# A decoder layer with routed experts: three scatter-add accumulators, another order of VectorE in the experts' loop, and bias and slot rows as bfloat16 sums

**Trace summary.** The page is one execution under the profiler, slowest core; times in us unless marked ns, Lnnn a source line. Parts: engine busy times, 40 slices in busy tenths (PEclk is TensorE's granted clock), DMA queues, the critical chain, the costliest instruction groups (busy, mean ns, idle before and its releaser), DMA issues.

```text
span 1014.3 us, 16773 instructions
## 1 busy us (share of the span) xinstructions
PE 854.8 (84%) x3675; PEld 586.7 (58%) x3676; DVE 519.4 (51%) x2603; ACT 295.8 (29%) x763; POOL 533.9 (53%) x511
## 2 busy tenths in 40 slices
PE   5878989997999598578659998899898988999980
PEld 2543566555655465346437766566676666776760
DVE  0243975697579759874614434333333333344435
ACT  1322232113221221101124433343344333343433
POOL 1420085477637773853726645454554554665653
PEclk9978998999899699787769999998899999999995
DMA  9439712241213118611436788887878788787767
GB/s 242 122 93 272 213 32 73 86 152 43 73 68 136 41 49 297 214 60 46 138 111 117 142 193 204 184 171 161 184 156 196 161 163 199 133 159 169 126 93 248
DMA packets 105376, 145.05 MB, mean 143 GB/s; under 512 B 14161, under 2 KB 84794, under 8 KB 105146
## 3 DMA queue, kind: packets, MB, share of 16 engines
q1 hardware_dynamic: 73817, 98.16, 33.4%
q0 software_dynamic: 30944, 45.96, 24.3%
q10 hardware_dynamic: 576, 0.52, 0.2%
HBM read 81.84 MB, written 62.76 MB: 143 GB/s over the span
## 4 chain that ended last, share of the span: by engine, by line
DMA 31%; PE 24%; issue 19%; POOL 13%; DVE 10%; ACT 1%; POOLq 1%; SPq 0%; ACTq 0%; DVEq 0%
DMA acc<-ye,tw 30%; POOL expert_rows L1744 8%; PE bank L881 4%; PE bank L673 4%; PE bank L558 3%; DVE p L1279 2%; PE bank L901 2%; POOL p L1735 2%; PE bank L700 2%; PE bank L665 1%; PE bank L615 1%; PE bank L689 1%; POOL acc L1791 1%; DVE cl L1322 1%; PE bank L894 1%
## 5 line engine op out<-in xcount | busy, mean ns | idle before, releaser
L1791 POOL DMA_INDIRECT acc<-ye,tw x164 | 254.9, 1554 | 217.4 <-DMA acc<-ye,tw 90.4
L881 PE MATMUL bank<-wgu,xgT 128*128 x672 | 225.6, 481 | 0.0
L1744 POOL DMA_INDIRECT expert_rows<-stg,slot x128 | 125.3, 979 | 101.7 <-DVE slot L1396 63.4
L881 PEld LDWEIGHTS bank<-wgu,xgT 128*128 128x128 f32 x672 | 126.5, 199 | 59.9 <-issue 7.7
L901 PE MATMUL bank<-wd,hT 88*128 x656 | 155.2, 379 | 0.0
L1592 DVE COPY tw<-twn 128x2 f32<-128x2 f32 x164 | 28.5, 175 | 207.7 <-DMA acc<-ye,tw 193.1
L901 PEld LDWEIGHTS bank<-wd,hT 88*128 88x128 f32 x656 | 118.2, 190 | 12.8
L1279 DVE CUSTOM_DVE_ANT_0 p<-bank,dj 128x128 f32<-128x128 f32 x512 | 109.8, 287 | 7.5 <-PE bank L644 4.7
L1153 ACT ACTIVATE sg<-bank 128x176 f32<-128x176 f32 x166 | 52.6, 317 | 205.7 <-PE bank L881 205.7
L1160 ACT ACTIVATE ye<-bank,tw 128x256 f32<-128x256 f32 x164 | 77.6, 473 | 78.8 <-PE bank L901 60.8
L1586 DVE COPY hT<-bank 88x256 f32<-88x256 f32 x166 | 62.6, 415 | 69.5 <-PE bank L894 69.5
(11 more groups left out here) (232 smaller groups left out, 1081.6 us busy)
## 6 DMA issues: line engine op xcount, KB each, us to landing
xg<-expert_rows SPq DMA_DIRECT2D x170, 160.5 KB, 2.7
wgu<-in_wgu SPq DMA_DIRECT2D x48, 352.0 KB
expert_rows<-pad SPq DMA_DIRECT2D x1, 10272.0 KB, 44.4
wd<-in_wd SPq DMA_DIRECT2D x48, 176.0 KB
wgu<-in_wgu SPq DMA_DIRECT2D x1, 5632.0 KB
key_table<-kcs SPq DMA_DIRECT2D x12, 256.0 KB
wd<-in_wd SPq DMA_DIRECT2D x1, 2816.0 KB
acc<-ye,tw POOLq DMA_INDIRECT x164, 4.5
```

What stands on the lines that cost most here:

```text
L881: last = mm(bank[u % 2][:, 0:2 * I_R], xgT[u][:, k, :], wgu[:, place[u], k, :].rearrange("p o i -> p (o i)"), start=(k == 0), stop=(k == K ...
L1744: g.indirect_dma_start(rows, bass.IndirectOffsetOnAxis(ap=slot[:, t, i:i + 1], axis=0), stg[:, t, :], None).then_inc(disp, 16)
L1791: g.indirect_dma_start(acc[u % 2], bass.IndirectOffsetOnAxis(ap=tw[u][:, 0:1].bitcast(I32), axis=0), ye[u][:], None, compute_op=ALU.add).t ...
```

**Timings so far.**

| | us |
|---|---|
| median of 3 runs | 1014.18 |
| lowest and highest | 1012.28, 1021.03 |
| the profiled execution's own time | 1016.19 |
| its span in the profile | 1014.3 |
| TensorE busy in the span | 854.8 (84%) |
| VectorE busy | 519.4 (51%) |
| ScalarE busy | 295.8 (29%) |
| GpSimd busy | 533.9 (53%) |
| scatter-adds | 164, the first issued at 531.7, the last at 984.9 |
| scatter-add, issue to landing | 3.7 / 4.5 / 7.6 (min / median / max) |
| mean granted TensorE clock | 0.916 of full speed |

**Task.**

```python
x = layernorm(x + linear_attention(x))         # gates = sigmoid(x @ Wg + bg): bg is the bias row
x = layernorm(x + cross_attention(x, ctx, seg))
# experts: E = 64, the best TOP_K = 8 of each token, hidden width I = 176
expert_out = vmap(lambda g, u, d: (silu(x @ g.T) * (x @ u.T)) @ d.T)(Wg, Wu, Wd)
routed = einsum('eth,te->th', expert_out, rw)  # rw: the weights of the chosen experts, 0 elsewhere
x = layernorm(x + routed + shared_mlp(x))
```

**Modification.** The scatter-adds go to three accumulators in turn. They lie in one DRAM tensor, and VectorE adds the accumulator's offset (`base`, one column per block) to the row numbers. GpSimd waits for the scatter-add of three blocks ago. In the loop, VectorE forms hh of blocks 2 and 3 ahead of the hand-over of blocks 0 and 1, and hT ahead of the next take; likewise for the other pair. A third accumulator is zeroed, and read and added at the end. The bias row of the gates and the slot row of the ranks enter their sums as three bfloat16 rows (at partitions 0, 32 and 64) whose sum is exact, multiplied by bfloat16 ones, where a float32 row of ones times the float32 row was.

```diff
+NACC = 3
+RA = B * S + P
+SPLIT = 2 * 32 + 1
-        acc = [dram(f"acc{i}", (B * S + P, C)) for i in range(2)]
+        acc_all = dram("acc", (NACC * RA, C))
+        acc = [acc_all[i * RA:(i + 1) * RA, :] for i in range(NACC)]
 # SyncE: zeros
-            sp.dma_start(acc[1][0:B * S, :].rearrange("(t p) c -> p t c", p=P),
-                         zero[:, 0:C].unsqueeze(1).broadcast_to([P, B * NT, C])).then_inc(st_pad, 16)
+            for i in range(1, NACC):
+                sp.dma_start(acc[i][0:B * S, :].rearrange("(t p) c -> p t c", p=P),
+                             zero[:, 0:C].unsqueeze(1).broadcast_to([P, B * NT, C])).then_inc(st_pad, 16)
 # SyncE: the end
-                for dst, src in ((fa[b], acc[0]), (fb[b], acc[1])):
+                for dst, src in ((fa[b], acc[0]), (fb[b], acc[1]), (fc[b], acc[2])):
 # TensorE: bias, and in ranks()
-                        last = mm(bk[:, 0:C], ones_row[:], bg_row[:], start=False, stop=True)
+                        if t == 0:
+                            pe.wait_ge(sm["dv_parts"], 5 + CREDIT)
+                        last = mm(bk[:, 0:C], ones_b[0:SPLIT, :], bg_parts[:], start=False, stop=True)
-                    mm(own, ones_row[:], slot0[:], start=True, stop=False)
+                    mm(own, ones_b[0:SPLIT, :], slot0_parts[:], start=True, stop=False)
 # VectorE: the parts
+            def split(parts, row, width, before):
+                lo = split_lo[:, :, 0:width]
+                v.tensor_copy(parts[0:1, :], row[:]).then_inc(sm["dv_parts"], 1)
...
+                v.tensor_tensor(lo[:, 0], row[:], parts[0:1, :], ALU.subtract).then_inc(sm["dv_parts"], 1)
...
+                v.tensor_copy(parts[32:33, :], lo[:, 0])
+                v.tensor_copy(split_hi[:, 0:width], lo[:, 0]).then_inc(sm["dv_parts"], 1)
...
+                v.tensor_tensor(lo[:, 1], lo[:, 0], split_hi[:, 0:width], ALU.subtract).then_inc(sm["dv_parts"], 1)
...
+                v.tensor_copy(parts[64:65, :], lo[:, 1]).then_inc(sm["dv_parts"], 1)
 # VectorE: take()
-                    v.tensor_copy(twn[u][:, 0:1].bitcast(I32), xg[u][:, C:C + 1].bitcast(I32))
+                    v.tensor_tensor(twn[u][:, 0:1].bitcast(I32), xg[u][:, C:C + 1].bitcast(I32), base[:, bass.ds(q + u, 1)], ALU.add)
 # VectorE: the loop
             gated_hidden((0, 1), 0)
+            hidden_T((0, 1), 0)
             take((2, 3), 0, row)
-            hidden_T((0, 1), 0)
             with dve.Fori(0, quads) as q:
+                gated_hidden((2, 3), q)
                 row = step_row(dve, "step", q + 1, 2 * UB)
                 hand_over((0, 1), q)
+                hidden_T((2, 3), q)
                 take((0, 1), q + 1, row)
-                gated_hidden((2, 3), q)
-                hidden_T((2, 3), q)
+                gated_hidden((0, 1), q + 1)
                 hand_over((2, 3), q)
+                hidden_T((0, 1), q + 1)
                 take((2, 3), q + 1, row)
-                gated_hidden((0, 1), q + 1)
-                hidden_T((0, 1), q + 1)
 # VectorE: the end
                 v.tensor_tensor(fa[b][:, ts], fa[b][:, ts], fb[b][:, ts], ALU.add).then_inc(fi["own"], 1)
+                dve.wait_ge(fi["own"], 4 * i + 1)
+                v.tensor_tensor(fa[b][:, ts], fa[b][:, ts], fc[b][:, ts], ALU.add).then_inc(fi["own"], 1)
 # GpSimd: the loop
-                    po.wait_ge(me["sc"][(u + 2) % UB], q * 16 + (32 if u >= 2 else 16))
+                    po.wait_ge(me["sc"][(u + 1) % UB], q * 16 + (32 if u == UB - 1 else 16))
-                    g.indirect_dma_start(acc[u % 2], bass.IndirectOffsetOnAxis(ap=tw[u][:, 0:1].bitcast(I32), axis=0), ye[u][:], None,
+                    g.indirect_dma_start(acc_all, bass.IndirectOffsetOnAxis(ap=tw[u][:, 0:1].bitcast(I32), axis=0), ye[u][:], None,
                                          compute_op=ALU.add).then_inc(me["sc"][u], 16)
```

More of the change, by code:

```diff
@@ L92, in decoder_layer @@
         bp = sb("bp", [P, C])
-        ones_row = sb("ones_row", [1, P])
+        bg_parts = sb("bg_parts", [SPLIT, C], BF16)
         wp = sb("wp", [P, KC, C])
@@ L114, in decoder_layer @@
         slot0 = sb("slot0", [1, E])
+        slot0_parts = sb("slot0_parts", [SPLIT, E], BF16)
         iota_e = sb("iota_e", [P, E])
@@ L175, in decoder_layer @@
         wout = sb("wout", [HD, H2, C])
+        split_lo = sb("split_lo", [1, 2, C])
+        split_hi = sb("split_hi", [1, C], BF16)
         part.pop().close()
@@ L239, in decoder_layer @@
         tabs = sb("tabs", [1, QROWS * QW], I32)
+        base = sb("base", [P, NACC * ((QROWS + UB) // NACC + 1)])
         xg = [sb(f"xg{u}", [P, XW]) for u in range(UB)]
@@ L251, in decoder_layer @@
         fb = [sb(f"fb{b}", [P, NT, C]) for b in range(B)]
+        fc = [sb(f"fc{b}", [P, NT, C]) for b in range(B)]
         stf = [sb(f"stf{b}", [P, NT, 6]) for b in range(B)]
@@ L262, in decoder_layer @@
         inputs_in = ((X0, X1), (X2, X3), (S3, S1), (S2, S0))
-        ld_w0, ld_wc, ld_w1, ld_w2, ld_in, st_fill, st_pad, st_blk, ld_tab, w_ld, ld_x, gath, disp = (
-            sem(s) for s in ("ld_w0", "ld_wc", "ld_w1", "ld_w2", "ld_in", "st_fill", "st_pad", "st_blk", "ld_tab", "w_ld", "ld_x", "gath", "disp"))
+        ld_w0, ld_bg, ld_wc, ld_w1, ld_w2, ld_in, st_fill, st_pad, st_blk, ld_tab, w_ld, ld_x, gath, disp = (
+            sem(s) for s in ("ld_w0", "ld_bg", "ld_wc", "ld_w1", "ld_w2", "ld_in", "st_fill", "st_pad", "st_blk", "ld_tab", "w_ld", "ld_x", "gath", "disp"))
         COUNTED = ("pe_set pe_kcat pe_in pe_qT pe_kv pe_den pe_on pe_y pe_x1T pe_qc pe_Q pe_cT pe_o pe_x2T "
@@ L271, in decoder_layer @@
                    "dv_set dv_z dv_f dv_bd dv_rec dv_oT dv_mv1 dv_x1p dv_x1 dv_ttr dv_L dv_A dv_p1 dv_c dv_x2p dv_mv2 dv_x2 "
-                   "dv_sel dv_stg dv_slot dv_sh dv_acc dv_end "
+                   "dv_parts dv_sel dv_stg dv_slot dv_sh dv_acc dv_end "
                    "held st_tab st_acc sc_all po_set po_xb po_rope po_mask po_D po_r1 po_p2 po_r2").split()
@@ L360, in _ @@
             load(wkr, "wkr", ld_w0)
+            load(bg_row, "bg_row", ld_bg)
             load_x(0)
             load(wcat, "wcat", ld_wc)
-            load(bg_row, "bg_row", ld_wc)
             load(wkc[:, :, 0:LAT], "wkvc", ld_w1)
@@ L451, in _ @@
             sp.dma_start(step_table[:, :, 2 * UB:QW], ring_dram.unsqueeze(0)).then_inc(ld_tab, 16)
-            sp.wait_ge(st_pad, 2 * 16)
+            sp.wait_ge(st_pad, NACC * 16)
             quads = quads_of(sp)
@@ L506, in _ @@
             last.then_inc(sm["pe_set"], 1)
-            pe.wait_ge(ld_wc, 2 * 16)
+            pe.wait_ge(ld_wc, 16)
             pe.wait_ge(sm["dv_set"], 1 + CREDIT)
@@ L721, in ranks @@
             def ranks(b, ts=ALL):
+                pe.wait_ge(sm["dv_parts"], 10 + CREDIT)
                 pe.wait_ge(sm["dv_sel"], n(b, NT, ts.stop))
@@ L1190, in _ @@
             v.memset(m512[:], 1.0 / LK)
-            v.memset(ones_row[:], 1.0)
+            v.memset(bg_parts[:], 0.0)
+            v.memset(slot0_parts[:], 0.0)
             v.memset(ones_b[:], 1.0)
@@ L1195, in _ @@
             dve.wait_ge(sm["dv_set"], 1 + CREDIT)
+            def split(parts, row, width, before):
+                lo = split_lo[:, :, 0:width]
+                v.tensor_copy(parts[0:1, :], row[:]).then_inc(sm["dv_parts"], 1)
+                dve.wait_ge(sm["dv_parts"], before + 1 + CREDIT)
+                v.tensor_tensor(lo[:, 0], row[:], parts[0:1, :], ALU.subtract).then_inc(sm["dv_parts"], 1)
+                dve.wait_ge(sm["dv_parts"], before + 2 + CREDIT)
+                v.tensor_copy(parts[32:33, :], lo[:, 0])
+                v.tensor_copy(split_hi[:, 0:width], lo[:, 0]).then_inc(sm["dv_parts"], 1)
+                dve.wait_ge(sm["dv_parts"], before + 3 + CREDIT)
+                v.tensor_tensor(lo[:, 1], lo[:, 0], split_hi[:, 0:width], ALU.subtract).then_inc(sm["dv_parts"], 1)
+                dve.wait_ge(sm["dv_parts"], before + 4 + CREDIT)
+                v.tensor_copy(parts[64:65, :], lo[:, 1]).then_inc(sm["dv_parts"], 1)
+            dve.wait_ge(ld_bg, 16)
+            split(bg_parts, bg_row, C, 0)
             def constants():
                 dve.wait_ge(ld_w2, 18 * 16)
+                split(slot0_parts, slot0, E, 5)
                 v.tensor_tensor(ident2[:], ident[:, 0:LAT], ident[:, LAT:P], ALU.add)
@@ L1592, in hand_over @@
                     v.tensor_copy(tw[u][:], twn[u][:]).then_inc(me["dv_tw"][u], 1)
+            for i in range(NACC):
+                last = v.memset(base[:].rearrange("p (n i) -> p n i", i=NACC)[:, :, i:i + 1], float(i * RA))
+            last.then_inc(sm["dv_set"], 1)
+            dve.wait_ge(sm["dv_set"], 3 + CREDIT)
             row = step_row(dve, "first", 0, 2 * UB)
@@ L1596, in _ @@
             gated_hidden((0, 1), 0)
+            hidden_T((0, 1), 0)
             take((2, 3), 0, row)
-            hidden_T((0, 1), 0)
             with dve.Fori(0, quads) as q:
+                gated_hidden((2, 3), q)
                 row = step_row(dve, "step", q + 1, 2 * UB)
```

(21 more changed lines are left out.)

**Outcome.** Change in run time: -3.4%.

The changed kernel takes 978.22 us in the median of 5 runs (976.07 to 983.03) against 1014.18 us (5 runs as well, 1010.06 to 1021.03); the ratio of the two is 0.9662, with a 95% interval of 0.9622 to 0.9702. It is 36 us faster by the medians, and 33.1 us by the two profiled spans (1014.3 and 981.2).

A forecast was written before the change was run, and what follows sets the result against it. The prediction took the experts' loop, about 455 us, to be bound by scatter-adds waiting for scatter-adds. It summed 1014 - 33 (loop) - 6 (rows) + 1 (zeros) + 5 (end) = 981 us, range 965 to 1000.

The forecast's parts named there:

- What bounds the loop: Experts' loop, about 455 us: with two accumulators a scatter-add starts only when the one two before it has landed.
- The size of the loop's gain: Experts' loop: 47 us less at TensorE's pace, of which 33 us were taken.
- The bound of 408 us: Experts' loop at TensorE's pace without a stall: 82 pairs of blocks at 4.98 us each.
- the shortfall: Experts' loop: 33 of 47 us expected, as DMA rises from 0.83 to about 0.9 busy and three scatters land more slowly.
- the rival that the DMA engines set the pace: Loop stays at 455 us, scatters land half later, total 1016 us; chances given: 0.07 within 1%, 0.03 slower.
- the new order of VectorE: In the loop, hh and hT go ahead of the hand-over's waits; part of the 33 us, no size of its own.
- The rows: Ahead of the loop: exact bfloat16 bias drops a float32 pair of 0.69 us per tile; with slot rows 6 us less.
- The end: After the loop: a third read of 2 MB and 16 tiles' more additions cost 5 us.
- The zeros: Zeroing the third accumulator: 2 MB more zeros written cost 1 us.

The follow-up runs named there:

- the second run: The changed kernel run once more, nothing altered, on a chip where the kernel before took 1009.92 us: 978.97 us, ratio 0.9685.

**Why the prediction was right.**

The prediction, 981 us within 965 to 1000, held: 978.22 us were measured. Its main cause is shown; one of its reasons was wrong, and three of its small terms were mis-sized and nearly cancelled, which is luck.

**What bounds the loop: right.** It said that with two accumulators the scatter-adds pace each other through their landings. The main cause of the measured gain is the third accumulator: alone, with the old order and float32 rows, it shortens the loop from 453.2 to 420.4 us and the kernel to 0.9789 of its time before (990.12 us); with bfloat16 rows and the old order, on one chip, it takes the loop from 455.2 to 419.2 us and the time from 999.65 to 972.48 us. Taken out of the changed kernel, it leaves 1015.26 us, where the kernel before took 1008.53 us on the same chip: no gain at all. The traces show the pace change hands. Before, the result ye stood ready 3.3 us in the median before its scatter-add was issued, and of the 122 scatter-adds for which the trace holds the landing that they had to wait for, 100 were issued within 1.1 us of it. With the third accumulator alone ye stood ready 1.8 us before, 3 of 40 were issued so soon after their landing, and TensorE's idle time in the loop fell from 28.4 to 7.9 us.

The wait that paces the loop can't just be dropped. The Trainium skill, "DMA: Bandwidth & Descriptors", "Rules for kernel authors", says that an accumulating DMA reads its destination and writes it back later, so that another DMA's write to the same bytes in between is lost, and that the earlier DMA's semaphore must be waited for. No run here let two additions to one accumulator overlap.

**The size of the loop's gain: right, 33 us forecast, 30.2 measured.** The bound of 408 us at TensorE's pace of 4.98 us for two blocks was nearly reached: long stretches of the changed loop run at that pace. The loop is 15 us above it: 9.8 us are TensorE's waits for late rows xg, and 5 us are TensorE's busy time above 408. TensorE's granted clock was 1.00 of full speed from 600 to 650 us, where it stood 0.4 us, and 0.93 from 800 to 850 us, where it stood 4.4 us; how much of the 5 us this makes isn't shown. The forecast put the shortfall down to DMA engines at about 0.9 and to slower landings. Over the loop the engines went only from 0.78 to 0.82 busy, and where they reached 0.94, from 600 to 650 us, TensorE was busy 49.6 of 50 us. The landings did get slower (of the second block of every four from 4.4 to 5.9 us in the median), but three accumulators could bear it. So the rival that the DMA engines set the pace fell, and the reason for the shortfall was another than the forecast's.

**The step that failed: that the new order of VectorE helps by putting hh and hT ahead of the waits.** TensorE's stalls did stand before hh, 27.9 us of them, and in the new order they are gone. But with two accumulators the new order made the kernel 15.6 us slower (999.65 to 1015.26 us) and the loop 12 us longer. TensorE then stood 39 us in all, 17.5 us of it for ye, which waited for the copy of row numbers and weights (tw) and with it for landings, and 15.7 us for late xg; in the old order it stood 33 us, nearly all before hh. From 700 to 760 us the chain that ended last held only scatter-adds and their issue in the new order, and long runs of TensorE's products in the old one. The scatter-adds were issued as soon after a recorded landing as before (0.8 us in the median), but the landings took longer, 5.0 against 4.7 us in the mean for the second block of every four; why they did stays open. With three accumulators the order brought nothing that was measured: the ratios are 0.9789 (old) and 0.9791 (new) with float32 rows, and 0.9638 (old) against 0.9662 and 0.9685 (new) with bfloat16 rows. It exchanged one stall for another. With the old order TensorE waited 7.0 us for hh and never for late xg, with the new one 9.8 us for xg (7.8 us in the second run) and not for hh. The late xg go with the later copying of row numbers out of xg (twn), for which SyncE's queue waited 140.0 us in the new order and 26.2 us in the old one. The stall before hh was where the delay showed, not what made it.

**The rows: direction right, term too small, 6 us forecast.** With float32 rows put back the kernel took 987.11 us, a ratio of 0.9791 against 0.9662; with only the bfloat16 rows left of the change, beside the offsets of the row numbers, it was at 0.9911 (0.9877 to 0.9944). With the old order and three accumulators the ratios are 0.9789 and 0.9638. So the rows are worth 9 to 15 us, each figure give or take 3 to 7 us. TensorE's busy time on the two kinds of rows fell from 11.6 + 6.9 to 4.7 + 2.3 us, 11.5 us, which is within what the times give; close to all of it may have counted. The forecast's 6 us isn't what its own terms give: 16 times three quarters of a 0.69 us pair is 8.3 us for the bias rows alone, and the slot rows come on top; it gave no reason for less. The Trainium skill, "FP8 and Floating Point Precision", "TensorE Precision Notes", says that true float32 takes four passes through the array. This case's trace shows two records of 0.477 us in the median for a float32 row of 256 columns and one of 0.274 us for the bfloat16 one, a factor of 3.5, near to the four passes.

**The end: 5 us forecast, 7.5 measured.** The third read and the additions lengthened the stretch after the last scatter-add from 29.4 to 36.9 us. The chain shows a wait of 8.4 us for the third buffer's read, and behind it two additions of 1.2 us each for every group of four tiles in place of one.

**The zeros: 1 us forecast, up to about 4.5 measured.** Their bytes were counted, but not what stands behind them in SyncE's queue: their issue holds it for 43 us in place of 31, the load of the next batch's xT is issued 12.7 us later, and TensorE waits 1.8 to 4.8 us for it in the five traces with three accumulators and not at all in the three with two. On one chip, with bfloat16 rows and the old order, the loop started 4.5 us later (517.4 against 512.9 us); with float32 rows it started no later (531.5 against 531.7 us, on two chips), and two kernels with all but equal code up to the loop started it 3.5 us apart, so the net cost lies between nothing and some 5 us. The terms miss by 3 to 9 us (rows), 2.5 us (end) and at most some 4 us (zeros), the first against the other two, and nearly cancel.

**What to carry to other kernels.**

When asynchronous read-modify-writes to one buffer must wait for each other, compare the time from one's issue over its landing to the next issue on that buffer with the number of buffers in turn times the pace of the rest. One more buffer is worth it as soon as the first is larger: here 5.5 us (453.2 us over 82 pairs; the medians, 4.5 us for the landing and 0.8 us from there to the issue, make 5.3) against 4.98 us with two, and 7.5 us with three. An engine that stalls before product X doesn't show that X stands in the wrong place. Look for what paces the chain: moving X ahead took its stall away here, and with two accumulators the kernel became 15.6 us slower, with three no faster. Count a buffer's fixed costs by what queues behind its zeroing and by its reduction at the end, here a later load for which TensorE stood 1.8 to 4.8 us, and 7.5 us, and not by bytes.

**What the runs showed of the hardware.**

A single zero fill of 2 MB, issued from SyncE behind a fill of 10 MB, held SyncE's queue for 31 to 34 us, and two of them for 40 to 43 us, so that small loads behind them were issued late. More scatter-adds in flight slowed each landing, by less than the room that the third accumulator gave. The traces hold the landing of only 41 to 123 of the 164 scatter-adds, but in all eight that of the second block of every four: from issue to landing it took 4.4, 4.6 and 4.9 us in the median with two accumulators and 5.1 to 5.9 us with three (five traces), while the loop of the changed kernel moved 175 in place of 162 GB/s. With two accumulators GpSimd issued a scatter-add 0.8 us in the median after the landing that it had to wait for, and in no kernel sooner than 1.86 us after its last one.
